# A graph layer: the second pass over the keys at two steps a pair, and the equal-key checks spread over the loop

**Trace summary.** The page is one execution under the profiler, slowest core; times in us unless marked ns, Lnnn a source line. Parts: engine busy times, 40 slices in busy tenths (PEclk is TensorE's granted clock), DMA queues, the critical chain, the costliest instruction groups (busy, mean ns, idle before and its releaser), DMA issues.

```text
span 1320.4 us, 17698 instructions
## 1 busy us (share of the span) xinstructions
PE 1006.6 (76%) x5052; PEld 663.8 (50%) x5052; DVE 954.0 (72%) x3322; ACT 397.5 (30%) x1543; POOL 879.5 (67%) x900
## 2 busy tenths in 40 slices
PE   6147887864478898778888898888887788779777
PEld 3133465632355565555555565555654465555454
DVE  7554787289777778887777778877767787688431
ACT  6462361111232332223323332133321333223121
POOL 5476777577777777777777777667775777777000
PEclk9579988977788998999889998789968899788977
DMA  7886577665666666666666666656665666666110
GB/s 169 215 240 179 157 198 195 181 177 151 180 182 176 180 180 179 177 192 179 189 186 179 178 171 176 166 164 184 174 169 147 167 174 181 189 187 170 53 32 17
DMA packets 128232, 222.58 MB, mean 169 GB/s; under 512 B 26058, under 2 KB 86371, under 8 KB 128132
## 3 DMA queue, kind: packets, MB, share of 16 engines
q0 software_dynamic: 54752, 152.23, 41.9%
q1 hardware_dynamic: 73236, 69.18, 18.7%
q10 hardware_dynamic: 144, 0.01, 0.0%
HBM read 188.52 MB, written 32.82 MB: 168 GB/s over the span
## 4 chain that ended last, share of the span: by engine, by line
DVE 38%; PE 30%; issue 10%; ACT 9%; DMA 8%; POOL 4%; SPq 1%; DVEq 0%; ACTq 0%; POOLq 0%
DVE hot L1108 9%; PE bank L1490 9%; ACT region L779 6%; DVE found L1093 4%; PE bank L1602 4%; POOL gath L618 3%; DVE match L1092 3%; PE bank L1442 2%; DVE match L1091 2%; DMA xn_in<-table 2%; PE bank L1594 2%; DMA region<-base_dram 2%; PE bank L1541 2%; DMA agg_dram<-s_out 2%; PE bank L1469 2%
## 5 line engine op out<-in xcount | busy, mean ns | idle before, releaser
L638 POOL DMA_INDIRECT gath<-table,cols x831 | 815.3, 981 | 299.5 <-issue 241.0
L1490 PE MATMUL bank<-gath,hot 128*64 128x256 f32 x1898 | 292.4, 460 | 177.0 <-DVE hot L1108 176.8
L1490 PEld LDWEIGHTS bank<-gath,hot 128*64 128x64 f32 x1898 | 149.5, 162 | 294.5 <-DVE hot L1108 201.8
L1108 DVE TENSOR_SCALAR hot<-iota_w,rel,wall 128x64 f32<-128x64 f32 x949 | 228.5, 342 | 4.5 <-DVE wall L1096 0.3
L779 ACT ACTIVATE region<-bank,head 125x32 f32<-125x32 f32 x400 | 110.5, 342 | 16.3 <-DVE head L1191 16.3
L1093 DVE TENSOR_REDUCE found<-match 128x14 f32<-128x686 f32 (+1 forms) x119 | 103.2, 867 | 4.1
L779 ACT ACTIVATION_READ_ACCUMULATOR region<-bank,head 125x1 f32 x400 | 98.5, 262 | 0.0
L832 ACT ACTIVATE region<-bank,sb_s 128x250 f32<-128x250 f32 x24 | 11.3, 469 | 284.8 <-PE bank L1659 256.6
L1617 PE MATMUL bank<-region 128*128 128x250 f32 x400 | 96.3, 383 | 0.0
L1442 PE MATMUL bank<-ident,region 125*128 125x125 f32 x400 | 68.9, 306 | 16.7 <-issue 8.8
L1617 PEld LDWEIGHTS bank<-region 128*128 128x128 f32 x400 | 73.3, 192 | 15.6 <-issue 8.4
(11 more groups left out here) (251 smaller groups left out, 1702.7 us busy)
## 6 DMA issues: line engine op xcount, KB each, us to landing
gath<-table,cols POOLq DMA_INDIRECT x831
agg_dram<-s_out SPq DMA_DIRECT2D x119, 64.0 KB
xn_in<-table SPq DMA_DIRECT2D x25, 250.0 KB
region<-in_x_dram SPq DMA_DIRECT2D x25, 250.0 KB
region<-agg_dram SPq DMA_DIRECT2D x25, 250.0 KB
base_dram<-region SPq DMA_DIRECT2D x25, 250.0 KB
region<-base_dram SPq DMA_DIRECT2D x25, 250.0 KB
out_dram<-region SPq DMA_DIRECT2D x25, 250.0 KB
```

What stands on the lines that cost most here:

```text
L638: pool.indirect_dma_start(gath[:, BT * par + i], None, table[0:N, :], bass.IndirectOffsetOnAxis(ap=cols[:, b, i:i + 1], axis=0)).then_inc( ...
L1108: return V.tensor_scalar(hot[:, k % 4, i], iota64, rel[:, b, c:c + 1], w, ALU.is_equal, ALU.mult)
L1490: last = M(bank[par][WINDOW * h:WINDOW * h + WINDOW, 0:D], hot[:, k % 4, i], gath[:, slot, 0:D], start=(s == (1 if b == h == 0 else 0)), s ...
```

**Timings so far.**

| what | value |
|---|---|
| median of 3 runs | 1330.25 us (1329.16 to 1332.39) |
| the profiled execution's own time | 1322.08 us |
| its span | 1320.4 us |
| TensorE matmul (PE) busy | 1006.6 us, 76% |
| VectorE (DVE) busy | 954.0 us, 72% |
| GpSimd (POOL) busy | 879.5 us, 67% |
| ScalarE (ACT) busy | 397.5 us, 30% |
| mean granted TensorE clock | 0.868 |
| chain that ended last | DVE 38%, PE 30%, issue 10%, ACT 9%, DMA 8%, POOL 4% |

**Task.**

```python
xn = layernorm(x)
# 1. graph part: both directions of each edge, weighted by its type
w = alpha[edge_type, 0]
g = segment_sum(w * (xn @ Wg)[dst], src) + segment_sum(w * (xn @ Wg)[src], dst) + bias
# 2. linear attention over all nodes, 8 heads of 32
q, k, v = split(xn @ Wqkv)
q = softmax(q, over the 32 of a head) * 32 ** -0.5
k = softmax(k, over all 6250 nodes)
context = k^T v                      # per head, 32 x 32
m = layernorm((q @ context) @ Wout) * gamma
x = x + g + m
# 3. shared MLP plus the best two of four expert MLPs, mixed by gates
z = layernorm(x)
out = x + shared_mlp(z) + gated_top2(experts(z), softmax(z @ gW + gb))
```

**Modification.** Three lists of the schedule are changed. The pairs of the second pass come every two steps instead of two pairs in three steps, that is at steps 12, 14, ..., 60 instead of 12, 13, 15, ..., 48. Its loads are issued four steps ahead of a pair instead of two; there are three buffers for them as before. The checks for equal keys come every 11 steps, at steps 19, 30, ..., 437, instead of every five thirds of a step, at steps 9, 11, ..., 73. As `MIX0` and the first of `MLP_AT` are counted from the end of the second pass, the work behind it starts 12 steps later; by the list's own rule the jobs start at

```diff
     EXP0 = QUADS - K_EARLY + 3
-    P2_AT = [EXP0 + 2 + (3 * n) // 2 for n in range(PAIRS)]
+    P2_AT = [EXP0 + 2 + 2 * n for n in range(PAIRS)]
     MIX0 = P2_AT[-1] + 3
     EVERY = 16
-    SAME_AT = {EXP0 - 2 + (5 * k) // 3: k for k in range(1, HALO)}
+    SAME_AT = {EXP0 - 2 + 11 * k: k for k in range(1, HALO)}
...
             def beside(step):
                 if step in STORE_AT:
                     store_sum(STORE_AT[step])
-                for n, o in due(step + 2, P2_AT, 0):
+                for n, o in due(step + 4, P2_AT, 0):
                     if n >= 3:
                         sp.wait_ge(c_mm, n - 2)
                     tv = table[0:N, 0:D]
```

**Outcome.** New time over old: 1.0069, so slower.

The changed kernel took 1341.06 us (median of 11 runs, 1334.16 to 1343.3) against 1332.39 us for the kernel before in the same runs (1324.18 to 1346.71). The ratio is 1.0069, with a 95% interval of 1.0040 to 1.0099: slower by 0.7%. Ratios and intervals are taken over the runs of a kernel that lie within 1.5% of its fastest, medians over all its runs. The profiled execution has a span of 1335.0 us against 1320.4 us; it exaggerates the difference somewhat, so sizes of effects are taken from the ratios and the traces are used to see where time goes.

A forecast was written before the change was run, and what follows sets the result against it. Three engines were taken to take turns, with gathers setting the front's pace and VectorE's checks delaying the mixture stretch. The sum was 1330 - 16 + 22 = 1336 us, with a range of 1315 to 1352 us.

The forecast's parts named there:

- slower as the likeliest outcome: Whole kernel: chance 0.48 for slower by over 0.3%, 0.14 for within 0.3%, 0.38 for faster by over 0.3%.
- a gain of 16 us at the front: Second pass: spread over 48 steps instead of 36, with earlier loads, it lets GpSimd recover lost gathers; 16 us gained.
- a loss of 22 us by the checks: Mixture stretch: 32 of 39 checks, 37 us of VectorE work, come after step 85; 22 us lost.
- six tenths of the late checks' time: Mixture jobs: checks ahead of VectorE's wait for ScalarE's exponential are hidden, others delay the chain; six tenths, 22 us, shows.
- a check and the read of its sum: VectorE, every check: 1.085 us for the check and 0.08 us for its sum, counted one after the other.
- they cost little there: Old place of the checks: many stood where VectorE idled, so they cost little; no size given.
- GpSimd's 11 missing gathers: Stretch from 240 to 330 us: GpSimd falls 11 gathers behind its own pace, about 14 us, most of it recoverable.
- 3 us more from its slower pace before: Ahead of the 240 to 330 us stretch: GpSimd's slower pace there gives perhaps 3 us more.
- The earlier loads: Second pass: TensorE waits 19.5 us for its loads; earlier loads were part of the 16 us gain, without own size.
- The other side: Main stretch: gathers, not VectorE, set the pace, only some 5 us of checks stay; 1319 us. Faster had chance 0.38.

**Why the prediction was right, and which of its terms were not.**

**The main cause.** The kernel got slower because 39 checks for equal keys, work of VectorE, were moved from a stretch in which VectorE was waiting anyway to one in which others wait for VectorE. With that one line changed in the old kernel it took 1345.1 us against 1329.5 us (ratio 1.0113, interval 1.0068 to 1.0158). With the checks back in their old place and the rest of the change kept, it took 1331.0 us (ratio 1.0014, 0.9980 to 1.0047), the time of the kernel before. This holds for the jobs of the mixture where the change put them: with these jobs four steps later in both kernels, the whole change, spread checks included, cost nothing that could be measured (see "What stays open" below).

**The total.** Forecast were 1336 us with slower as the likeliest outcome, from a gain of 16 us at the front and a loss of 22 us by the checks. Measured were 1341.06 us against 1332.39 us in the same runs, +0.7%, inside the range of 1315 to 1352 us and on the forecast side. But both terms of the sum were too large, and they made up for each other; that the total came within 9 us is in part luck.

**The checks: right in kind, too large in size.** The forecast was that six tenths of the late checks' time shows, 22 us net. For the move alone, 15.6 us were measured in the old kernel, and about 7 us in the changed one (1.0069 with the checks spread, 1.0014 with them put back; some 1 to 13 us). All 39 together cost 13 us in the changed kernel (1.0069 with them, 0.9971 without). The forecast also counted a check and the read of its sum as 1.17 us, but the two overlap: without the checks VectorE is busy for 39.8 us less, 1.02 us a check. Of their time about half shows in the old kernel: over bodies 20 to 40 with the checks spread alone, VectorE had 14.7 us more work and the stretch took 7.2 us more, at the same granted clock of 0.91. (In the changed kernel the traces of this stretch differ in clock, 0.92 against 0.89, and don't show it.) The rest falls into VectorE's own waits for ScalarE's gate exponential and for a query, which shrink from 59.7 to 51.8 us over these bodies, while TensorE waits 59.4 instead of 53.5 us for one-hot rows. In their old place the checks cost about 5 us (nothing to 10 us by the interval) of the 39.8 us that VectorE spends on them; the forecast that they cost little there held.

**The wider second pass: right at the front, wrong in what it is worth.** The forecast was that GpSimd's 11 missing gathers, about 14 us, come back and stay gained, with 3 us more from its slower pace before. They came back: 24, 24 and 24 gathers in the three stretches of 30 us that had 17, 22 and 22. At body 12 of 60 the changed kernel was 21 us ahead. The failed step is that this was booked as a gain of 16 us to the end. Without the spread checks the rest of the change measured 1.0014, and without any checks in either kernel 0.9971 against 0.9964: nothing. With the checks spread in both it measured 1.0069 against 1.0113, perhaps 6 us gained, which is not clear. The traces show where the lead went.

First, bodies 12 to 20 took 167.0 us instead of 149.3 us, and still 158.9 us with the checks put back. TensorE waited 36.5 and 35.6 us for one-hot rows there, against 23.3 us, and VectorE 7 us for gathers, where it had waited for none. GpSimd was still 13 gathers ahead of the old kernel at 520 us (316 against 303), but 3 at 700 us (446 against 443): its gain became gathers issued further ahead of their use, 26 instead of 17 at body 20, where others set the pace.

Second, part of the lead is only order. When body 12 was done, the old kernel had started two jobs of the mixture (steps 80 and 96) and the changed one one (step 92), and the work is owed. It is paid late: between bodies 40 and 52 TensorE does 996 matmuls in the changed kernel and 940 before, while between bodies 12 and 20 it does 644 and 650. In the old list the jobs have an empty place of eight steps beyond the usual spacing between steps 388 and 412, which the changed list has filled: bodies 48 to 52, whose rows follow for the old and the changed kernel (length; busy time of TensorE, its weight loads, VectorE, ScalarE and GpSimd, with instructions; granted clock; DMA share; GB/s), take 65.8 us before and 78.4 us in the changed kernel. How much each is worth in the whole was not isolated.

```profile
1062.49:1128.28 65.79, 57.56 (x302) 37.77 (x300) 49.39 (x176) 20.73 (x98) 50.23 (x52) 0.92 0.64 174
```

```profile
1064.98:1143.38 78.40, 64.23 (x332) 42.23 (x332) 62.54 (x226) 22.80 (x103) 56.71 (x56) 0.89 0.59 169
```

**The earlier loads: a size that came out near nothing.** TensorE's wait for the pass's rows was 19.5 us before and 18.5 us with the loads issued four steps ahead. There are still three buffers, and a load waits for the product three pairs back, which the earlier issue doesn't change. The loads were not changed alone, so this is read from the two traces.

**The other side.** By the strongest case for faster, GpSimd sets the pace of the main stretch and the checks vanish in slack. It rested on 24 gathers in 30 us at 390 to 420 us, but the row has 22 there, with VectorE busy for 21.5 of 30 us. In the main stretch GpSimd doesn't set the pace: with the checks alone spread, bodies 20 to 40 got longer by half of the checks' time, with the same 275 us of GpSimd work.

**What stays open.** Where the jobs stand against the rest of the loop matters in the changed kernel by as much as the checks, and no theory held. With the jobs four steps later the changed kernel took 1329.3 us against 1334.0 us of the kernel before (0.9956, 0.9916 to 0.9995), 1.1% less than the changed kernel itself, and this with the checks spread; the traces put that gain between bodies 4 and 20 and show no cause. That it beats the kernel before is not clear, as its 12 runs go from 1318.8 to 1345.5 us. With the same edit the old kernel took 1327.0 us (0.9962, 0.9919 to 1.0005), which is not a clear difference. So the zero measured for the wider pass holds for jobs that start at step 92, not for the pass by itself. And at four steps later in both kernels the whole change, checks included, makes no difference (0.9956 against 0.9962).

**What a check takes.** The Trainium skill (VectorE: DVE Perf Modes, section on the TRN2 errata) states (N + 151) cycles at 0.96 GHz for an fp32 tensor_tensor of N elements per partition; taken as an estimate for a check of 896 elements that is 1091 ns. The check is another operation, a scalar_tensor_tensor with a running sum, and the trace has 1082 to 1085 ns for it and 81 ns for the read of the sum: it agrees within 1%.

**What to carry to other kernels.**

Before moving optional work off a crowded place, ask on which engine's idle time it stands now: 39 checks, 39.8 us of VectorE's time, cost about 5 us where VectorE waited anyway, and 20 us (1.0113 against 0.9964) spread evenly over the loop. An even spread is not a cheap one; by the waits in these traces, work is cheapest ahead of a wait that its engine has in any case, though no run here placed the checks so. And a lead early in a long loop is worth only what the later stages can't take back: compare the two traces at equal progress of all the work, the deferred part included, and ask whether the engine that gained still sets the pace later, before a gain at the front is booked to the end.

**What the runs showed of the hardware that was not expected.**

The same kernel varies from run to run on one core (the kernel before from 1321.93 to 1352.20 us over 29 runs, 2.3%), and part of that shows in the granted clock of TensorE: the fastest of these runs had a mean clock of 0.866, the slowest 0.856. The clock differs between like stretches of one execution too. Four bodies without checks, of nearly the same work, in four places: kernel before, then the kernel before without checks, then the changed one without checks, twice in the same trace.

```profile
603.10:676.90 73.80, 61.44 (x334) 41.06 (x333) 59.12 (x218) 22.69 (x103) 55.84 (x58) 0.93 0.66 184
```

```profile
674.30:749.10 74.80, 63.03 (x334) 41.90 (x333) 59.55 (x219) 22.76 (x104) 54.19 (x57) 0.91 0.64 177
```

```profile
592.30:667.40 75.10, 62.10 (x332) 41.46 (x332) 59.17 (x219) 22.75 (x104) 55.06 (x56) 0.91 0.63 176
667.40:746.90 79.50, 66.44 (x332) 43.80 (x332) 59.21 (x219) 22.67 (x103) 54.68 (x56) 0.87 0.60 169
```

VectorE has 59 us of work in each, but at a granted clock of 0.87 TensorE is busy 66.4 us and the stretch takes 79.5 us, against 61.4 us and 73.8 us at 0.93. The trace doesn't say which of the two comes first, the lower clock or the longer stretch. Differences of 5 us between two single traces can be this alone; the sizes above rest on the ratios of several runs and, for the checks, on bodies 20 to 40 at the same clock. Where stretches at unlike clocks are compared, as for bodies 12 to 20, the traces show where the time goes rather than how much of it has one cause.
